# Convolution mask spread on TensorE from a few rows, and two steps of attention 1 reordered

**Profiler page.** One profiled execution on the slowest core, in us unless ns is written; L12 is line 12 of the kernel. 1 busy time (PEld: TensorE's weight loads), 2 busy tenths in 40 slices (PEclk: granted clock), 3 DMA queues, 4 the chain that ended last, 5 costly groups with the idle time before them and its releaser, 6 DMA issues.

```text
span 72.7 us, 1979 instructions; the slowest of 8 cores (70.9 to 72.7 us)
## 1 busy us (share of the span) xinstructions
PE 64.5 (89%) x800; PEld 48.5 (67%) x800; DVE 36.4 (50%) x127; ACT 31.7 (44%) x70; POOL 17.6 (24%) x60
## 2 busy tenths in 40 slices
PE   2999599999989799695979999999989999899960
PEld 2678357968453574373858988976655789789930
DVE  0062335252362676985278149436573763483250
ACT  6700001244941732515956814792201698318500
POOL 6530004377517000000400300400239104800000
PEclk9999999999999999999999999999999999999999
DMA  0997999999400000000000000000000000000000
GB/s 7 262 151 173 273 195 206 208 219 312 146 14 9 0 9 0 0 0 0 0 14 0 5 0 9 0 0 0 0 0 9 0 0 0 0 9 18 0 0 18
DMA packets 2953, 4.12 MB, mean 57 GB/s; under 512 B 608, under 2 KB 2176, under 8 KB 2944
## 3 DMA queue, kind: packets, MB, share of 16 engines
q1 hardware_dynamic: 2944, 3.99, 23.2%
HBM read 3.91 MB, written 0.07 MB: 55 GB/s over the span
## 4 chain that ended last, share of the span: by engine, by line
PE 65%; DVE 10%; DMA 9%; ACT 6%; issue 3%; POOL 2%; SPq 2%; DVEq 0%
PE PS L293 12%; PE PS L372 9%; DMA pack_mask<-in_mask_dram 9%; PE PS L346 5%; PE PS L225 4%; PE PS L393 3%; DVE b_turned L1072 3%; ACT b_P L942 3%; PE PS L652 2%; PE PS L724 2%; PE PS L616 2%; ACT L950 2%; POOL ln_rstd L238 2%; PE PS L773 2%; PE PS L754 2%
## 5 line engine op out<-in xcount | busy, mean ns | idle before, releaser
L225 PE MATMUL PS<-zeros 128*128 128x256 bf16 x78 | 13.0, 317 | 1.3 <-POOL zeros L536 1.3
L225 PEld LDWEIGHTS PS<-zeros 128*128 128x128 bf16 x78 | 8.0, 114 | 4.1 <-POOL zeros L536 1.3
L300 ACT ACTIVATE m_hid<-PS 128x512 f32<-128x512 f32 x16 | 8.8, 592 | 4.2 <-PE PS L293 4.2
L293 PE MATMUL PS<-m_xT,wc 64*128 64x128 f32 x128 | 10.0, 285 | 0.0
L236 POOL TENSOR_SCALAR ln_var<-ln_mv 128x1 f32<-128x1 f32 x8 | 1.8, 219 | 33.9 <-DVE ln_mv L231 33.9
L372 PE MATMUL PS<-m_hid,w 128*64 128x128 f32 x128 | 8.8, 277 | 0.0
L293 PEld LDWEIGHTS PS<-m_xT,wc 64*128 64x128 f32 x128 | 8.5, 187 | 0.2
L382 DVE SCALAR_TENSOR_TENSOR m_tmp<-PS,pack_late,m_gb 128x128 f32<-128x128 f32 x16 | 4.9, 346 | 5.8 <-PE PS L372 3.1
L372 PEld LDWEIGHTS PS<-m_hid,w 128*64 128x64 f32 x128 | 7.0, 137 | 0.7 <-DVE m_tmp L382 0.2
L238 POOL TENSOR_TENSOR ln_rstd<-ln_var,nhalf 128x1 f32<-128x1 f32 x8 | 4.5, 563 | 0.7
L942 ACT ACTIVATE b_P<-PS 128x1024 f32<-128x1024 f32 x3 | 3.0, 1023 | 3.3 <-PE PS L773 3.3
(11 more groups left out here) (191 smaller groups left out, 114.1 us busy)
## 6 DMA issues: line engine op xcount, KB each, us to landing
w<-in_w_dram SPq DMA_DIRECT2D x8, 128.0 KB, 6.8
w<-in_w_dram SPq DMA_DIRECT2D x2, 512.0 KB, 10.0
pack_mask<-in_mask_dram SPq DMA_DIRECT2D x2, 256.0 KB, 5.1
pack_attn<-in_attn_dram SPq DMA_DIRECT2D x1, 387.5 KB, 7.6
Xg<-in_x_dram SPq DMA_DIRECT2D x1, 256.0 KB, 2.7
pack_attn<-in_attn_dram SPq DMA_DIRECT2D x1, 240.0 KB, 8.3
pack_late<-in_late_dram SPq DMA_DIRECT2D x1, 180.0 KB, 9.3
pack_conv<-in_conv_dram SPq DMA_DIRECT2D x1, 130.0 KB, 5.3
```

What stands on the lines that cost most here:

```text
L225: pe.matmul(bank(at)[:, 0:256], zeros[:, 0:128], zeros[:, 0:256], start=True, stop=True, skip_group_check=True)
L293: last = pe.matmul(bank(HID_BANK + 2 * step + r)[:, PX * i:PX * i + PX], wc1[l][half_rows(r), e, 128 * c:128 * c + 128], xpT[half_rows(r), ...
L300: act.activation(hid[:, k, at:at + 2 * CH, :].rearrange("p i x -> p (i x)"), bank(HID_BANK + 2 * step + r), ACT.Gelu)\
```

**Timings so far.**

| what | value |
|---|---|
| median of 3 runs | 74.42 us (lowest 74.14) |
| profiled execution | 74.49 us, span of the slowest core 72.7 us |
| spans of the 8 cores | 70.9 to 72.7 us |
| busy: PE, PEld, DVE, ACT, POOL | 64.5, 48.5, 36.4, 31.7, 17.6 us |
| filler matmuls (L225) | 78 records, 13.0 us busy |
| chain that ended last, by engine | PE 65%, DVE 10%, DMA 9% (all of it `pack_mask`), ACT 6% |
| transfers | 3.99 MB on one queue, the bulk over by 20 us |

**Task.**

```python
def _L0_conv_ref(mat0, mat1, mask, Alpha, ...):     # mask is 8 x 16 x 16, one row of 256 pixels per rank r
    m1 = mat1 * Alpha
    return jnp.einsum('bchw,ocr,rhw->bohw', mat0, m1, mask)

x = x + _L0_conv_ref(_gn(x), L0_conv_mat1, L0_conv_mask, L0_conv_Alpha, 1, 1)
x = x + _L1_conv_ref(_gn(x), L1_conv_qkv_w, L1_conv_qkv_b, L1_conv_out_w, L1_conv_out_b)   # attention 1
t = _to_tokens(x)
t = t + _L2_attn_ref(_ln_t(t), L2_attn_Wq, ...)                 # attention 2, causal, 8 heads
t = t + _L2_ffn_ref(_ln_t(t), L2_ffn_Wg, ...)                   # 8 experts, top 2
t = t + _L3_attn_ref(_ln_t(t), L3_attn_Wk, ...)
t = t + _L3_ffn_ref(_ln_t(t), L3_ffn_Wr, ...)
```

**Change tried.** The masks are no longer a pack in memory order: eight rows of 256 floats are loaded to partitions 0, 32, 64 and 96 of a zeroed tile `mask_rows` (two rows each), right behind the image. TensorE spreads them over 64 partitions each with a stationary operand that has ones in the first row of each 32-row tile, into PSUM banks 1, 2, 3 and 5, and VectorE reads the masks there. `wqkv` moves from the pack of attention 2 to that of attention 1. The matmul of the group sums of the second norm goes ahead of the `wv1` x `wo1` products; on GpSimd the power of that norm goes ahead of two preparations; in attention 1 the exponentials go ahead of the copy to `base`, and the transposes of the probabilities and their copy ahead of half of the work on the experts' weights. The fillers are fewer.

```diff
     "attn1": (("ident", 128), ("groupavg", 128), ("signs", CONTRASTS), ("fold", C), +("wqkv", (QK + NKV) * HD), ("wq1", C), ...
-    "attn2": (("wqkv", (QK + NKV) * HD), ("rope", 2 * HALF * HD), ...
+    "attn2": (("rope", 2 * HALF * HD), ...
...
+        mask_rows, first = sb("mask_rows", [128, 2 * HW]), sb("first", [128, 1])
...
-        WARM = {"start": 24, "variance": 6, "first_image": 4, "second_image": 6, "masked_images": 2, "conv": 4, "image": 3, "moments": 4, "norm": 6, "first_values": 1, ...
+        WARM = {"start": 14, "variance": 3, "first_image": 3, "second_image": 3, "conv": 3, "image": 5, "norm": 3, ...
+        MASK_BANK = (1, 2, 3, 5)
...
             sp.dma_start(Xg[:, 0:2 * HW], a["x"][:, 0:2 * HW]).then_inc(ld.x, 16)
-            sp.dma_start(packs["mask"][:, 0:2 * HW], a["mask"][:, 0:2 * HW]).then_inc(ld.mask[0], 16)
+            sp.wait_ge(s.blank, 1)
+            sp.dma_start(mask_rows[0:128:ROW, :], a["mask"][0:128:C, :].rearrange("r (j x) -> j r x", j=NJ)).then_inc(ld.mask, 16)
             sp.dma_start(packs["conv"][:, :], a["conv"]).then_inc(load["conv"], 16)
-            sp.dma_start(packs["mask"][:, 2 * HW:], a["mask"][:, 2 * HW:]).then_inc(ld.mask[1], 16)
...
# gpsimd
             gp.tensor_scalar(cent[:, :], fold, 1.0 / C, None, ALU.subtract).then_inc(s.cent, 1)
+            gp.wait_ge(s.gn2_var, 1)
+            gp.tensor_tensor(rstd1[:, :], gvar[:, :], nhalf[:, 0:1], ALU.pow).then_inc(s.gn2_rstd, 1)
             gp.tensor_scalar(less0[:, :], fold, fold[:, 0:1], None, ALU.subtract).then_inc(s.cent, 1)
             gp.tensor_copy(ident16[:, :], ident).then_inc(s.casts, 1)
-            gp.wait_ge(s.gn2_var, 1)
-            gp.tensor_tensor(rstd1[:, :], gvar[:, :], nhalf[:, 0:1], ALU.pow).then_inc(s.gn2_rstd, 1)
...
# tensor
             keep_warm(pe, 0, WARM["start"])
+            pe.wait_ge(s.blank, 3)
+            pe.wait_ge(ld.mask, 16)
+            for r in range(2):
+                for j in range(NJ):
+                    last = pe.matmul(bank(MASK_BANK[j])[half_rows(r), 0:HW], first[rows(j), :].to_broadcast([ROW, C]),
+                                     mask_rows[rows(j), HW * r:HW * r + HW], start=True, stop=True)
+                    if r:
+                        last.then_inc(s.mask_ps, 1)
             pe.wait_ge(s.gn1_var, 1)
...
-                if j in (1, 2):
-                    keep_warm(pe, 0, WARM["masked_images"])
...
             pe.wait_ge(load["attn1"], 16)
+            pe.wait_ge(s.gn2_mv, 2)
+            pe.matmul(bank(5)[:, 0:2 + CONTRASTS], part("attn1", "groupavg"), mv1[:, :], start=True, stop=True).then_inc(s.gn2_ps, 1)
             pe.matmul(bank(7)[:, 0:C], part("attn1", "wv1")[0:C, :], part("attn1", "wo1")[0:C, 0:C], ...)
             pe.matmul(bank(6)[:, 0:1], part("attn1", "wo1")[0:C, :], part("attn1", "bv1")[0:C, :], ...)
-            keep_warm(pe, 0, WARM["moments"])
-            pe.wait_ge(s.gn2_mv, 2)
-            pe.matmul(bank(5)[:, 0:2 + CONTRASTS], part("attn1", "groupavg"), mv1[:, :], start=True, stop=True).then_inc(s.gn2_ps, 1)
-
-            pe.wait_ge(load["attn2"], 16)
...
-            pe.wait_ge(s.wc, 1)          # from ahead of the keys' matmuls ...
+            pe.wait_ge(s.wc, 1)          # ... to behind the values' matmuls
...
-            for e in (0, 2):
-                first_weights(0, e)
-            pe.wait_ge(s.base, 1)
+            first_weights(0, 0)
             for h in range(HALF):
                 pe.wait_ge(g1.p, h + 1)
                 ...
-            keep_warm(pe, 0, WARM["first_values"])
+            first_weights(0, 2)
+            pe.wait_ge(s.base, 1)
...
# scalar
-            act.wait_ge(s.base_ps, 1)
-            act.activation(base[:, :, :], PS[:, 5:7, 0:C], ACT.Copy).then_inc(s.base, 1)
             for h in range(HALF):
                 act.wait_ge(g1.nmx, h + 1)
                 act.activation(a1.P[:, h, :], bank(A1_S[h])[:, 0:HW], ACT.Exp, ...)
+            act.wait_ge(s.base_ps, 1)
+            act.activation(base[:, :, :], PS[:, 5:7, 0:C], ACT.Copy).then_inc(s.base, 1)
+            act.wait_ge(g1.pt_ps, 2)
+            act.activation(a1.PT[:, 2:4, :]..., bank(3)[:, 0:HW], ACT.Copy).then_inc(g1.pt[1], 1)
             act.wait_ge(s.w1_ps[0], 1)
             first_weights_out(0, 0)
-            act.wait_ge(g1.pt_ps, 2)
-            act.activation(a1.PT[:, 2:4, :]..., bank(3)[:, 0:HW], ACT.Copy).then_inc(g1.pt[1], 1)
...
# vector
+            dve.memset(mask_rows[:, :], 0.0).then_inc(s.blank, 1)
+            dve.memset(first[:, :], 0.0).then_inc(s.blank, 1)
+            dve.wait_ge(s.blank, 2)
+            for j in range(NJ):
+                last = dve.memset(first[ROW * j:ROW * j + 1, :], 1.0)
+            last.then_inc(s.blank, 1)
             dve.wait_ge(ld.x, 16)
...
             for j in range(NJ):
-                if j % 2 == 0:
-                    dve.wait_ge(ld.mask[j // 2], 16)
+                dve.wait_ge(s.mask_ps, j + 1)
                 if j == 2:
                     dve.wait_ge(load["conv"], 16)
                     dve.wait_ge(s.gn1_rstd, 1)
                     dve.scalar_tensor_tensor(out=conv_w[:, :, :], ...)
                 dve.scalar_tensor_tensor(out=xm[:, j, :], in0=Xg[:, 0:HW], scalar=mv0[:, 0:1],
-                                         in1=part("mask", "mask")[:, HW * j:HW * j + HW],
+                                         in1=bank(MASK_BANK[j])[:, 0:HW],
```

More of the change, by code:

```diff
@@ L39 @@
     "conv": (("m1", NJ * C), ("alpha", NJ)),
-    "attn1": (("ident", 128), ("groupavg", 128), ("signs", CONTRASTS), ("fold", C), ("wq1", C), ("wk1", DUP * C), ("wv1", DUP * C),
+    "attn1": (("ident", 128), ("groupavg", 128), ("signs", CONTRASTS), ("fold", C), ("wqkv", (QK + NKV) * HD), ("wq1", C), ("wk1", DUP * C), ("wv1", DUP * C),
               ("wo1", DUP * C), ("bq1", 1), ("bk1", 1), ("bv1", 1), ("bo1", 1)),
-    "attn2": (("wqkv", (QK + NKV) * HD), ("rope", 2 * HALF * HD), ("wo2", C), ("mask_mn", 128), ("mask_nm", 128)),
+    "attn2": (("rope", 2 * HALF * HD), ("wo2", C), ("mask_mn", 128), ("mask_nm", 128)),
     "late": (("wg2", E), ("wg3", E), ("bg2", E), ("bg3", E), ("b1_2", E * CH), ("b1_3", E * CH), ("b2_2", EP), ("b2_3", EP),
@@ L92, in build @@
         Xg = sb("Xg", [128, 2 * HW + PX])
-        packs = {p: sb("pack_" + p, [128, width(p)]) for p in PACKS}
+        packs = {p: sb("pack_" + p, [128, width(p)]) for p in PACKS if p != "mask"}
+        mask_rows, first = sb("mask_rows", [128, 2 * HW]), sb("first", [128, 1])
         w1 = [sb("w1_2", [128, EP, HID]), sb("w1_3", [128, EP, HID])]
@@ L183, in build @@
         ld.x, ld.own, ld.w1_2, ld.w1_3, ld.w2_2, ld.w2_3, ld.stored = sems("ld_", "x own w1_2 w1_3 w2_2 w2_3 stored")
-        ld.mask = [sem(f"ld_mask_{i}") for i in range(2)]
+        ld.mask = sem("ld_mask")
         ld.b1 = [sem(f"ld_b1_{l}") for l in range(2)]
-        load = {p: sem("ld_" + p) for p in PACKS}
+        load = {p: sem("ld_" + p) for p in PACKS if p != "mask"}
+        s.mask_ps, s.blank = sems("", "mask_ps blank")
         s.cent, s.chain, s.pchain, s.fills, s.casts, s.b1T, s.b1z, s.b1_in, s.gn1_var, s.gn1_rstd = sems("", "cent chain pchain fills casts b1T b1z b1_in gn1_var gn1_rstd")
@@ L488, in qM_at @@
             return bank((4, 0)[h])[:, (HW, 0)[h]:(HW, 0)[h] + HW]
-        WARM = {"start": 24, "variance": 6, "first_image": 4, "second_image": 6, "masked_images": 2, "conv": 4, "image": 3, "moments": 4, "norm": 6, "first_values": 1, "third_scores": 4,
+        WARM = {"start": 14, "variance": 3, "first_image": 3, "second_image": 3, "conv": 3, "image": 5, "norm": 3, "third_scores": 4,
                 "third_probabilities": 2, "third_values": 6, "third_turned": 2, "third_query": 2}
         A1_S = (4, 0)
+        MASK_BANK = (1, 2, 3, 5)
         FILLS = 12
@@ L635, in _ @@
             for h in range(HALF):
-                w = part("attn2", "wqkv")[half_rows(h), :]
+                w = part("attn1", "wqkv")[half_rows(h), :]
                 halves_in = w[:, qk_cols].rearrange("p (n k d) -> p n k d", n=QK, k=2)
-                to = bank(3)[half_rows(h), :]
+                to = bank(1)[half_rows(h), :]
                 halves_out = to[:, QK * HD:2 * QK * HD].rearrange("p (n k d) -> p n k d", n=QK, k=2)
@@ L893, in _ @@
             act.wait_ge(s.wc_ps, 1)
-            act.activation(wc[:, :], bank(3)[:, 0:QKV], ACT.Copy).then_inc(s.wc, 1)
+            act.activation(wc[:, :], bank(1)[:, 0:QKV], ACT.Copy).then_inc(s.wc, 1)
             act.wait_ge(s.x1, 1)
@@ L915, in _ @@
                                accum_out=a1.den[:, h:h + 1]).then_inc(g1.p, 1)
+            act.wait_ge(s.base_ps, 1)
+            act.activation(base[:, :, :], PS[:, 5:7, 0:C], ACT.Copy).then_inc(s.base, 1)
+            act.wait_ge(g1.pt_ps, 2)
+            act.activation(a1.PT[:, 2:4, :].rearrange("p k x -> p (k x)"), bank(3)[:, 0:HW], ACT.Copy).then_inc(g1.pt[1], 1)
             act.wait_ge(s.w1_ps[0], 1)
             first_weights_out(0, 0)
-            act.wait_ge(g1.pt_ps, 2)
```

(1 more changed line is left out.)

**Estimate beforehand.** The opening was taken as bound by the masks' load, with nearly everything to the end hanging on conv_w. Savings of 1.8 + 0.8 + 0.6 + 0.3 = 3.5 us gave 70.9 us, range 69.5 to 72.9.

**Effect.** Run time went down by 2.8%.

The kernel went from 74.5 to 72.34 us (medians); the ratio is 0.972, with a 95% interval of 0.965 to 0.978. Every ratio in this document leaves out executions more than 1.5% above the fastest of their kernel, or with one die over 1% longer than the other at a lower clock; of the four executions of each kernel here that is one, 83.07 us before and 77.59 after. In the one of 77.59 us two of the eight cores had a mean granted TensorE clock of 0.887 and 0.953 and spans of 75.8 and 72.6 us; this comes back in the last experiment. In the profiled executions the span of the slowest core went from 72.7 to 70.4 us, the spans of the eight cores from 70.9-72.7 to 69.6-70.4 us.

A forecast was written before the change was run, and what follows sets the result against it.

The forecast's parts named there:

- The masks: Opening: 504 KB less at the queue's head lets conv_w start at 6.7 instead of 8.5 us, 1.8 us saved.
- The small load: Opening: the small mask load should be in at 4.3 us, when the fourteen start fillers end.
- the spreading: Opening, on TensorE: 1.5 us until the first mask is whole, so at 5.8 us.
- The half rate: Opening: the spreading's matmuls run at half the rate of 16 records in 1.09 us seen later in the kernel.
- The fillers between the convolution's products: Convolution: without these fillers it ends near 8.5 instead of 11.1 us, another 0.8 us beyond the earlier conv_w.
- The group sums ahead of the weight products and fillers: Second norm: the sums no longer wait behind wv1 products and fillers until 12.89 us, 0.6 us saved.
- The pack of attention 1: Load before the group sums: lands at 8 to 8.7 us instead of 10.7, ahead of the sums at 9.7.
- Attention 1: Attention 1: the second probabilities' copy no longer waits for a copy of weights, 0.3 us saved.
- The danger that was priced too low: Convolution and attention 1: fewer, broken fillers keep TensorE slow, spreading takes 3 us, ending at 74.6; slower had chance 0.04.
- nothing later would give the gain back: Rest of the kernel: the 3.5 us stays whole, since the experts' weights also arrive about 2 us sooner.

The follow-up runs named there:

- the last experiment: Changed kernel rerun unedited: 73.65 to 77.36 us, ratio 0.996; and with 13 fillers instead of 5 before the attention 1 pack's wait: 72.39 to 75.42 us, 0.975.

**Why the prediction held, and where its sum was off.**

**The outcome.** 70.9 us was forecast, within 69.5 to 72.9, 3.5 us faster; 72.34 was measured, 2.2 us faster. The main cause of the gain is the one that was named: the masks, 512 KB at the head of the load queue, held the scaled convolution weights until 8.50 us on the slowest core, and with eight mask rows instead they are made from 6.93 us on. That is 1.57 of the 2.3 us of span. With the masks and their fillers put back in the changed kernel this start went back to 8.49 us and the span from 70.4 to 71.9.

**The masks: 1.8 us forecast, 1.57 measured.** The size came near by luck, from two errors against each other. The small load was to be in at 4.3 us and was in at 5.27 on the slowest core (3.85 us from issue to landing for 8 KB), and the spreading was priced at 1.5 us to the first mask where it took 0.74, all 16 records 0.69. The half rate that this price assumed was there on two other cores, where the records took 1.11 and 1.16 us.

**The fillers between the convolution's products: 0.8 forecast, 0.83 measured.** From the scaled weights to the result took 2.63 us before and 1.80 after; with the masks put back and these fillers still left out it stayed at 1.82, so this gain does not hang on the masks.

**The group sums ahead of the weight products and fillers: 0.6 forecast, 0.52 measured.** This is read from the timelines; no run put this order alone back. The pack of attention 1 was estimated at 8 to 8.7 us and landed by 7.7 on the slowest core, but at 9.1 and 9.2 on two others, where it held the sums.

**Attention 1: the step that failed.** The forecast took 0.3 us off, since the copy of the second half's turned probabilities no longer waits for a copy of weights. The stretch grew by 0.40 us, from 2.89 to 3.29. The copy did not come sooner: it starts 2.01 us behind the first maxima in both kernels, because the transposes that it reads end only 0.04 us before it, as late as the copy of weights did. So the term was worth nothing. And the forecast did not look at what the edit put into TensorE's order: eight matmuls on the experts' weights between the transposes and the values' matmuls, which therefore start 2.50 us behind the maxima instead of 2.09. The eight used to run while TensorE waited for the exponentials. With the eight alone put back ahead of the transposes the stretch took 2.89 us again, and with ScalarE's order put back as well still 2.89. This is 0.7 us of the 1.2 us by which the sum was too high against the spans.

**What the sum left out: 0.16 us.** From the group sums to the first maxima it took 4.91 us instead of 4.75; TensorE stands idle ahead of the group sums and of the queries' matmuls where fillers ran before. With eight more fillers ahead of the group sums the stretch took 4.83 to 4.85 us on seven of eight cores, so about 0.07 us belongs to the first of these places. That the rest belongs to the second, where fillers went from 6 to 3, is argued only.

**The danger that was priced too low.** The slower end, 74.6 us, was put on TensorE keeping its low rate through the convolution and attention 1 for want of fillers, with 3 us for the spreading; the spreading took at most 1.16 us on any core with a trace. In the profiled execution of the result the convolution ran at the high rate on all cores, but of the four executions one took 77.59 us with two cores at a lowered clock.

In seven further executions the danger showed in two ways. On a core where the spreading began at 5.17 us the convolution's 16 records took 1.98 us instead of 1.19. And on a core with a gap of half a microsecond before the group sums the granted clock fell to 0.50 between 12 and 13 us, until after 19 us. Over these executions 15 of 56 cores had a mean granted clock under 0.98, and the kernel took 73.65 to 77.36 us against 74.06 to 82.53 before, a ratio of 0.996 with an interval of 0.989 to 1.002: no gain that can be told. Eight more fillers at the wait for the pack of attention 1 left 1 of 48 cores low and gave a ratio of 0.975, 72.39 to 75.42 us. That nothing later would give the gain back was also too sure: with attention 1 in the order of before, TensorE waited 1.35 us for the experts' weights on one core, and its clock fell from there.

The Trainium skill, "TensorE: Matmul & The Clock Gate", section "What's actually happening", says that the low rate is the default and that activity releases it; the traces agree as to the start, where the first 14 fillers took 3.17 us and eight behind the convolution 1.18. As to the fall they agree in part: the clock stayed at 1.000 on a core whose fillers lasted and was 0.953 on average on one where they ran out, but two cores with gaps of 0.48 and 0.52 us kept theirs.

**What to carry to other kernels.**

An edit that moves work out of one engine's way puts it into another place of an in-order engine: read both timelines, and move side work only into a stretch in which that engine would wait anyway, as TensorE waits for the exponentials here. Fillers are not spare time: when a load moves earlier, the waits that they covered move too. In these runs a number that fitted the latest landing among the cores (13 and not 5) cost 0.4 us on the middle core and was worth it for the slowest. Look at the clock and span of every core before judging by one.

**What the runs showed of the hardware that was not expected.**

- A load of 8 KB, eight rows of 1 KB into four partitions, took 3.85 us from issue to landing behind the image; on another queue the spreading that waits for it began at 4.40 to 6.70 us on the eight cores of one execution, 5.3 us after its issue at worst.
- Sixteen records of 32x64 tiles with 256 columns, eight float32 matmuls on four row tiles, took 0.69 us on some cores and 1.16 on others; the granted clock in the profile is 1.00 for both, so the lower rate of the first microseconds shows in durations alone.
- A gap of 0.49 us on TensorE, at 9.3 us, was followed by a granted clock of 0.50 from between 12 and 13 us to between 19 and 20 us on that core, though the engine was busy from 10 us on; from the group sums to the end of attention 1 that cost 2.3 us. Cores with gaps of 0.48 and 0.52 us kept their clock, and why one falls and another does not stays open.
